# Graph attention on eight cores: the dst products of most batches move from VectorE to GpSimd

## The chip, the cores and the metric

The kernel runs on the 8 cores of one Trainium2 chip. Each core computes 1024 of the 8192 output rows, all cores run the same program on their own rows, and nothing is exchanged between them. The metric is the device time in microseconds of the slowest core. One run may be profiled; the profile shows the slowest core of that run.

## What is computed

One graph attention layer, a residual and a layer norm, in float32. x is 8192 x 256, adj an 8192 x 8192 matrix of zeros and ones with about 0.2% ones.

```python
h = x @ W.T
src = h @ a1
dst = h @ a2
e = leaky_relu(src[:, None] + dst[None, :], negative_slope=0.2)
e = where(adj == 0, -9e15, e)
attention = softmax(e, axis=1)
out = layernorm(x + attention @ h, axis=-1)
```

The kernel does not form h. It uses attention @ (x @ W.T) = (attention @ x) @ W.T, and dst = x @ (W.T a2), so a dst value of a node is the dot product of its row of x with one fixed vector of 256 numbers, `dst_vec`.

## The kernel before

**Tiling.** A core keeps its 1024 rows on the free axis. The 8192 nodes that the attention sums over lie on the partitions, in 64 blocks of 128. For each block b there is a tile `w` of 128 x 1024 attention weights (not yet normalised), and TensorE adds x(b) times w(b) to four PSUM banks `acc`. Blocks are grouped into 17 batches: batch 0 is blocks 0 and 1, batch 1 blocks 2 and 3, batch 2 blocks 4 to 7, and so on in fours.

**Two kinds of block.** A whole block takes TensorE 3.43 us in full float32, a split one 2.72 us with rounded operands (fp32r): 48 "split" blocks write w = w_hi + w_lo and x = x_hi + x_lo and make three cheap passes (w_hi x_hi, w_hi x_lo, w_lo x_hi; twelve matmuls of 512 columns, `pe_pass`). 16 "whole" blocks, 0, 2, 3, 7, 11, ... 55, use full float32 (`pe_whole_block`). From block 4 to 55 each group of four has three split blocks and a whole one; the last eight blocks are split.

**Who makes what.** For a block: VectorE makes `w` (L573) from the row part in PSUM, the node value `node_q` and the adjacency tile, and adds v times w to the row sums in PSUM (`vec_sums`, L607). ScalarE rounds w to `w_hi` (L497). GpSimd makes `w_lo` = w - w_hi (L416). For a batch: one engine multiplies the x blocks by `dst_vec`, elementwise, into a buffer `x_work` (`x_dst_product`, L298): this is the "dst product", 128 x 1024 for a batch of four blocks. ScalarE then sums each block of it to a dst value (L453, the "dot products"), and takes exponentials that give `node_q` and `node_v` (L458, L459). Later ScalarE scales x by node_v into the same buffer, or into `x_whole` for a whole block (L475), rounds it to `x_hi` (L482), and GpSimd makes `x_lo` (L305).

**Order and buffers.** There is no scheduler. Each engine runs its own list, and tables of block numbers say at which block of the loop an engine does a batch's step: `X_DST_AT` (the product on VectorE, behind that block's w), `DOTS_AT`, `SCALE_AT`, `X_HI_AT`. `w`, `w_hi` and `w_lo` have four buffers: the w of block b waits for w_lo of block b-4 (or, where that was whole, for TensorE), and w_hi and w_lo of block b wait for TensorE's block b-4. `x_work` has two buffers: the product of batch m waits for x_lo of batch m-2. At a split block at which VectorE has a product, GpSimd waits for that product ahead of its w_lo, so that the two don't run side by side. TensorE starts a split block when w_hi and x_lo are there, and waits for w_lo ahead of the third pass.

**Transfers.** SyncE issues every transfer, in one order: the first 8 adjacency tiles with the first parts of x between them, then one tile for each w made, and one part of x (8 blocks, 1 MB) with every fourth of them. x stays on chip. The part with blocks 8 to 15, which batches 3 and 4 need, is issued at 8.61 us.

**The end.** Behind block 63 come the row sums, the product with W.T, the residual and the layer norm. A second, general round exists for inputs outside a safe range; it isn't run here.

Of the kernel before, what the change touches and what calls it, by code (L numbers as in the profile page):

```python
# [57 lines left out]
BATCHES = len(BATCH_ENDS)  # L58
# [1 line left out]
WHOLE = (0, 2, *range(3, LAST_WHOLE + 1, 4))  # L60
PARTS = tuple(b for b in range(BLOCKS) if b not in WHOLE)
WHOLE_SLOTS = 3
FIRST_STEADY = 8


def first_block(m):
    return BATCH_ENDS[m - 1] if m else 0


SUMS_AT = {0: (), 1: (), 2: (0, 1), BLOCKS - 1: (BLOCKS - 2, BLOCKS - 1), **{b: (b - 1,) for b in range(3, BLOCKS - 1)}}  # L70
X_DST_AT = {2: 2, 5: 3, 8: 4, 10: 5, 14: 6, 17: 7}
DOTS_AT = {0: [(1, range(2))], 1: [(2, range(2))], 2: [(2, range(2, 4))], 5: [(3, range(2))], 6: [(3, range(2, 4))],
           8: [(4, range(2))], 9: [(4, range(2, 4))], 11: [(5, range(2))], 12: [(5, range(2, 4))],
           15: [(6, range(2)), (6, range(2, 4))], 18: [(7, range(2))], 19: [(7, range(2, 4))]}
SCALE_AT = {3: 2, 7: 3, 10: 4, 13: 5, 16: 6, 20: 7}
X_HI_AT = {3: 2, 7: 3, 11: 4, 14: 5, 18: 6, 22: 7}
for _m in range(FIRST_STEADY, BATCHES):
    X_DST_AT[first_block(_m) - 8] = _m
    DOTS_AT.setdefault(first_block(_m) - 7, []).append((_m, range(2)))
    DOTS_AT.setdefault(first_block(_m) - 5, []).append((_m, range(2, 4)))  # L80
    SCALE_AT[first_block(_m) - 4] = _m
    X_HI_AT[first_block(_m) - 2] = _m
WARM_UPS = 3
RING = 4
X_RING = 2 * QUAD
X_SLOTS = 2
POOL_DST = (1,)
VEC_DST = tuple(m for m in range(BATCHES) if m not in POOL_DST)
TAIL = 1
NORM_ENDS = [2, 4, 6, 8]  # L90
NORMS = len(NORM_ENDS)
# [13 lines left out]
def gat_kernel(nc, x_quads, adj, x_rows, x_rows_t, W_a, W_t, out):  # L105
# [3 lines left out]
    with ExitStack() as ctx:  # L109
        def sb(name, shape, dt=F32):  # L110
            return ctx.enter_context(nc.sbuf_tensor(name, shape, dt))

        def sem(name):
            return ctx.enter_context(nc.semaphore(name))
# [7 lines left out]
        x_lo = sb("x_lo", [P, X_RING, F], F32R)  # L122
        x_work = sb("x_work", [P, X_SLOTS, QUAD, F])
        x_whole = sb("x_whole", [P, WHOLE_SLOTS, F])
# [52 lines left out]
        x_dst_pool = sem("x_dst_pool")  # L177
        x_dst_vec = sem("x_dst_vec")
# [60 lines left out]
        def batch(m):  # L239

            return range(BATCH_ENDS[m - 1] if m else 0, BATCH_ENDS[m])
# [51 lines left out]
        def x_dst_product(eng, ops, made, m):

            eng.wait_ge(x_loaded[sum(end <= batch(m)[0] for end in X_ENDS)], 16)
            if m >= X_SLOTS:
                wait_work_used(eng, 0, m - X_SLOTS)
            ops.tensor_tensor(work(m), x_blocks(m), dst_vec[:, :].unsqueeze(1).broadcast_to([P, len(batch(m)), F]),  # L298
                              ALU.mult).then_inc(made, 1)

        def pool_x_lo(pool, r, m):

            pool.wait_ge(x_hi_ready, parted_before(r, m + 1))
            wait_x_place(pool, r, m)
            nc.gpsimd.tensor_tensor(x_place(x_lo, m), part_work(m), x_place(x_hi, m).bitcast(F32),  # L305
                                    ALU.subtract).then_inc(x_lo_ready, 1)

        def parts_made(r, b):

            return r * len(PARTS) + sum(n <= b for n in PARTS)  # L310
# [27 lines left out]
        def made_before(r, b, ring):  # L338

            return r * BLOCKS + b + 1 - ring  # L340
# [65 lines left out]
        def pool_round(pool, r):  # L406
            pool_x_lo(pool, r, 0)
            for b in range(BLOCKS):
                if b not in WHOLE:
                    pool.wait_ge(hi_ready, parts_made(r, b))  # L410
                    if r == 0 and b in X_DST_AT:

                        pool.wait_ge(x_dst_vec, VEC_DST.index(X_DST_AT[b]) + 1)
                    if made_before(r, b, RING) > 0:
                        pool.wait_ge(block_done, made_before(r, b, RING))
                    nc.gpsimd.tensor_tensor(w_lo[:, b % RING, :], w[:, b % RING, :],  # L416
                                            w_hi[:, b % RING, :].bitcast(F32), ALU.subtract).then_inc(lo_ready, 1)
                if b in X_HI_AT:
                    pool_x_lo(pool, r, X_HI_AT[b])

        def pool_residual(pool, r):
            pool.wait_ge(res_loaded, 16 * (r + 1))
            for t in ACT_TILES:
                wait_product_used(pool, r, t)
                nc.gpsimd.tensor_tensor(res[:, t, :], res[:, t, :], divided[:, ACT_TILES.index(t), :],  # L425
                                        ALU.add).then_inc(res_pool, 1)

        @block.gpsimd
        def _(pool):
            pool.wait_ge(dst_vec_ready, 1)  # L430
            for m in POOL_DST:
                x_dst_product(pool, nc.gpsimd, x_dst_pool, m)
            pool_round(pool, 0)
            pool_residual(pool, 0)
            pool.wait_ge(flag_ready, 1)
            flag = pool.value_load(unsafe[0:1, 0:1], min_val=0, max_val=1)
            with pool.If(flag > 0):
                pool.wait_ge(scan_done, 1)
                nc.gpsimd.partition_all_reduce(row_max, node_max[:, :], P,
                                               bass.bass_isa.ReduceOp.max).then_inc(max_ready, 1)  # L440
                pool_round(pool, 1)
                pool_residual(pool, 1)


        def act_dst(act, m, part):

            if m in POOL_DST:
                act.wait_ge(x_dst_pool, POOL_DST.index(m) + 1)
            else:
                act.wait_ge(x_dst_vec, VEC_DST.index(m) + 1)  # L450
            for k in part:
# [13 lines left out]
        def act_scale_x(act, r, m):  # L465

            if r == 0:
                act.wait_ge(node_ready, m + 1)
            elif m >= X_SLOTS:
                wait_work_used(act, r, m - X_SLOTS)  # L470
            for k, b in enumerate(batch(m)):
                if b in WHOLE:
                    wait_x_whole_free(act, r, b)
                to = scaled_x(m, k, b)
                last = nc.scalar.activation(to, x_sb[:, b, :], ACT.Copy, scale=node_v[:, b:b + 1])  # L475
            last.then_inc(x_scaled, 1)

        def act_x_hi(act, r, m):

            act.wait_ge(x_scaled, r * BATCHES + m + 1)  # L480
            wait_x_place(act, r, m)
            nc.scalar.copy(x_place(x_hi, m), part_work(m)).then_inc(x_hi_ready, 1)  # L482

        def act_round(act, r):
# [4 lines left out]
            for b in range(BLOCKS):  # L489
# [8 lines left out]

                if b in SCALE_AT:
                    act_scale_x(act, r, SCALE_AT[b])  # L500
                if b in X_HI_AT:
                    act_x_hi(act, r, X_HI_AT[b])
                if r == 0:
                    for m, part in DOTS_AT.get(b, ()):
                        act_dst(act, m, part)
# [62 lines left out]
        def vec_weights(dve, b):  # L568

            wait_nodes(dve, b)  # L570
            wait_adj(dve, 0, b)
            wait_w_free(dve, 0, b)
            nc.vector.scalar_tensor_tensor(w[:, b % RING, :], row_ps[:, :], node_q[:, b:b + 1],  # L573
                                           adj_block(b).bitcast(U32), ALU.max, ALU.min).then_inc(w_ready, 1)
# [43 lines left out]
        def vec_round(dve, r, link):  # L618
            for b in range(BLOCKS):
# [270 lines left out]
```

## Time and profile before

| | us |
|---|---|
| median of 3 runs | 225.43 (225.22 to 225.91) |
| the profiled execution | 225.25 |
| its span, first to last instruction, slowest core | 223.4 |
| spans of the 8 cores | 222.3 to 223.4 |
| TensorE busy | 210.4 (94%) |
| VectorE busy | 189.8 (85%) |
| GpSimd busy | 147.9 (66%) |
| ScalarE busy | 131.9 (59%) |

The span is what the trace covers; 1.85 us of the profiled execution lie outside of it. Busy shares are means over the whole span: the first 14 us and the last 17 us are start and end work, and between them lies the loop over the 64 blocks. TensorE's clock was granted in full through the loop. "Start to start" below is the distance from one instruction's start to the next one's on the same engine, which is less than the duration in the trace, as the end of one overlaps the next.

### The profile page before, as it was taken

How to read it: one execution, taken by the hardware profiler on the slowest of the kernel's cores; microseconds unless marked ns; L12 is line 12 of the kernel's file. 1: busy time of each engine (PE TensorE's matmuls, PEld its weight loads, DVE VectorE, ACT ScalarE, POOL GpSimd, SP SyncE). 2: the span in 40 equal slices, each digit the busy share in tenths (PEclk: the TensorE clock that was granted, in tenths of full speed). 3: DMA queues.
4: the chain of work that ended last, by engine and by line, in shares of the span. 5: the costliest groups of instructions: out<-in, count | busy, mean ns of one | idle time of the engine just before them, and what ended most of it. 6: DMA issues, size and time to landing. Idle time of an engine off the chain costs nothing.

```text
span 223.4 us, 2661 instructions; the slowest of 8 cores (222.3 to 223.4 us)
## 1 busy us (share of the span) xinstructions
PE 210.4 (94%) x780; PEld 146.2 (65%) x780; DVE 189.8 (85%) x195; ACT 131.9 (59%) x307; POOL 147.9 (66%) x72
## 2 busy tenths in 40 slices
PE   8899998999999999999999999999999999999940
PEld 7335365575857577676868585858585858888830
DVE  0167999999999898989898999989898999990581
ACT  2163748785953866666666666566666766451370
POOL 0034366977776788786969595959596999991210
PEclk9999999999999999999999999999999999999995
DMA  5999999999999999565656996647474610000033
GB/s 117 260 355 330 347 320 334 341 328 309 326 296 290 238 286 279 181 199 175 199 167 205 290 270 177 240 125 224 139 230 144 209 74 0 0 3 0 0 101 100
DMA packets 14789, 45.86 MB, mean 205 GB/s; under 512 B 1328, under 2 KB 3888, under 8 KB 14768
## 3 DMA queue, kind: packets, MB, share of 16 engines
q1 hardware_dynamic: 14768, 45.62, 65.4%
q14 instruction: 13, 0.11, 0.2%
q8 instruction: 8, 0.13, 0.2%
HBM read 44.57 MB, written 1.05 MB: 204 GB/s over the span
## 4 chain that ended last, share of the span: by engine, by line
PE 62%; DVE 11%; issue 9%; DMA 7%; SPq 4%; POOL 4%; ACT 1%; DVEq 0%; ACTq 0%; POOLq 0%
PE acc L752 43%; PE acc L766 15%; DMA adj_sb<-adj 7%; DVE sum_ps L607 5%; DVE x_work L298 4%; POOL w_lo L416 2%; SPq L346 2%; POOL x_lo L305 2%; SPq L354 1%; PE sum_ps L800 1%; ACT res L540 1%; PE row_ps L800 1%; PE sum_ps L816 1%; SPq L372 1%; DVE res L652 0%
## 5 line engine op out<-in xcount | busy, mean ns | idle before, releaser
L416 POOL TENSOR_TENSOR w_lo<-w,w_hi 128x1024 fp32r<-128x1024 f32 x48 | 114.7, 2403 | 35.3 <-ACT w_hi L497 25.7
L497 ACT CAST w_hi<-w 128x1024 fp32r<-128x1024 f32 x48 | 50.4, 1051 | 58.3 <-DVE w L573 58.1
L573 DVE SCALAR_TENSOR_TENSOR w<-row_ps,node_q,adj_sb 128x1024 f32<-128x1024 f32 x63 | 80.4, 1276 | 1.4 <-DMA adj_sb<-adj 1.4
L607 DVE SCALAR_TENSOR_TENSOR sum_ps<-w,node_v,sum_ps 128x1024 f32<-128x1024 f32 x63 | 80.5, 1278 | 0.2
L766 PE MATMUL acc<-w,x_whole 128*128 128x512 f32 x128 | 57.7, 593 | 0.7 <-DVE w L583 0.3
L752 PE MATMUL acc<-w_hi,x_hi 128*128 128x512 f32 x192 | 57.4, 420 | 0.0
L752 PE MATMUL acc<-w_lo,x_hi 128*128 128x512 f32 x192 | 52.8, 396 | 2.3 <-POOL w_lo L416 2.3
L752 PE MATMUL acc<-w_hi,x_lo 128*128 128x512 f32 x192 | 51.5, 389 | 0.0
L752 PEld LDWEIGHTS acc<-w_hi,x_hi 128*128 128x128 f32 x192 | 35.7, 188 | 14.2 <-issue 7.7
L752 PEld LDWEIGHTS acc<-w_lo,x_hi 128*128 128x128 f32 x192 | 35.3, 188 | 13.1 <-POOL w_lo L416 6.2
L766 PEld LDWEIGHTS acc<-w,x_whole 128*128 128x128 f32 x128 | 24.1, 189 | 26.4 <-issue 23.2
L752 PEld LDWEIGHTS acc<-w_hi,x_lo 128*128 128x128 f32 x192 | 36.0, 188 | 7.7
L305 POOL TENSOR_TENSOR x_lo<-x_work,x_hi 128x768 fp32r<-128x768 f32 (+2 forms) x16 | 30.3, 1894 | 7.4 <-ACT x_hi L482 7.4
L453 ACT ACTIVATE x_work<-x_work 128x256 f32<-128x256 f32 x64 | 26.0, 407 | 10.7 <-DVE x_work L298 10.0
L298 DVE TENSOR_TENSOR x_work<-x_sb,dst_vec 128x1024 f32<-128x1024 f32 (+1 forms) x16 | 24.1, 1506 | 8.4 <-POOL x_lo L305 6.5
L475 ACT ACTIVATE x_work<-x_sb,node_v 128x256 f32<-128x256 f32 x47 | 20.3, 496 | 0.1
L482 ACT CAST x_hi<-x_work 128x768 fp32r<-128x768 f32 (+2 forms) x16 | 13.3, 832 | 0.2
L453 ACT ACTIVATION_READ_ACCUMULATOR x_work<-x_work 128x1 f32 x64 | 12.0, 187 | 0.0
L298 POOL TENSOR_TENSOR x_work<-x_sb,dst_vec 128x512 f32<-128x512 f32 x1 | 1.3, 1266 | 13.6 <-DMA x_sb<-x_quads 13.6
L425 POOL TENSOR_TENSOR res<-res,divided 128x256 f32<-128x256 f32 x3 | 2.2, 727 | 9.4 <-ACT divided L534 9.4
L745 PE MATMUL row_ps<-rows_t,src_vec 128*128 128x512 f32 x8 | 5.9, 910 | 0.6 <-DMA rows_t<-x_rows_t 0.6
L475 ACT ACTIVATE x_whole<-x_sb,node_v 128x256 f32<-128x256 f32 x13 | 6.4, 493 | 0.0
(55 smaller groups left out, 70.6 us busy)
## 6 DMA issues: line engine op xcount, KB each, us to landing
adj_sb<-adj SPq DMA_DIRECT2D x64, 512.0 KB, 5.0
x_sb<-x_quads SPq DMA_DIRECT2D x7, 1024.0 KB, 14.3
rows_t<-x_rows_t SPq DMA_DIRECT2D x2, 512.0 KB, 7.7
res<-x_rows SPq DMA_DIRECT2D x1, 1024.0 KB, 8.5
out<-res SPq DMA_DIRECT2D x4, 256.0 KB, 3.2
x_sb<-x_quads SPq DMA_DIRECT2D x2, 256.0 KB, 8.9
x_sb<-x_quads SPq DMA_DIRECT2D x1, 512.0 KB, 10.3
w_a<-W_a SPq DMA_DIRECT2D x1, 258.0 KB, 2.7
```

The costliest lines, as they stand in the source:

```text
L298: ops.tensor_tensor(work(m), x_blocks(m), dst_vec[:, :].unsqueeze(1).broadcast_to([P, len(batch(m)), F]), ALU.mult).then_inc(made, 1)
L305: nc.gpsimd.tensor_tensor(x_place(x_lo, m), part_work(m), x_place(x_hi, m).bitcast(F32), ALU.subtract).then_inc(x_lo_ready, 1)
L416: nc.gpsimd.tensor_tensor(w_lo[:, b % RING, :], w[:, b % RING, :], w_hi[:, b % RING, :].bitcast(F32), ALU.subtract).then_inc(lo_ready, 1)
L453: last = nc.scalar.activation(work(m)[:, k, :], work(m)[:, k, :], ACT.Copy, accum_out=dst[:, b:b + 1])
L475: last = nc.scalar.activation(to, x_sb[:, b, :], ACT.Copy, scale=node_v[:, b:b + 1])
L482: nc.scalar.copy(x_place(x_hi, m), part_work(m)).then_inc(x_hi_ready, 1)
L497: nc.scalar.copy(w_hi[:, b % RING, :], w[:, b % RING, :]).then_inc(hi_ready, 1)
L573: nc.vector.scalar_tensor_tensor(w[:, b % RING, :], row_ps[:, :], node_q[:, b:b + 1], adj_block(b).bitcast(U32), ALU.max, ALU.min).then_in ...
L607: made = nc.vector.scalar_tensor_tensor(sum_ps[:, :], w[:, b % RING, :], v, sum_ps[:, :], ALU.mult, ALU.add)
L745: last = nc.tensor.matmul(row_ps[:, at], src_vec[:, k, 0:1].to_broadcast([P, P]), rows_t[:, k, at], start=(k == 0), stop=(k == FK - 1))
L752: last = nc.tensor.matmul(acc[:, h, f, :], x_part[:, b % X_RING, f * P:(f + 1) * P], w_part[:, b % RING, h * BANK:(h + 1) * BANK], start=F ...
L766: last = nc.tensor.matmul(acc[:, h, f, :], x_whole[:, WHOLE.index(b) % WHOLE_SLOTS, f * P:(f + 1) * P], w[:, b % RING, h * BANK:(h + 1) * ...
```

## The change

GpSimd makes the dst products of all batches but 0 and 2. It has its own table for them, `POOL_DST_AT`: the product of batch 3 at block 1, of batch 4 at block 3, of batch 5 at block 7, of batch 6 at block 11, and from batch 7 on at the block that lies nine ahead of the batch's first one, which is always a whole block, for which GpSimd makes no w_lo. VectorE keeps the products of batches 0 and 2 and has none from block 3 on. `x_work` has three buffers in place of two. ScalarE's tables move with it for batches 3 to 7, and the steady pattern starts at batch 7 in place of 8. GpSimd's wait for VectorE's product ahead of a w_lo is removed. (The general round has no dst products; the third buffer loosens its waits alone.)

```diff
-FIRST_STEADY = 8
+FIRST_STEADY = 7
-X_DST_AT = {2: 2, 5: 3, 8: 4, 10: 5, 14: 6, 17: 7}
-DOTS_AT = {0: [(1, range(2))], 1: [(2, range(2))], 2: [(2, range(2, 4))], 5: [(3, range(2))], 6: [(3, range(2, 4))],
...
+VEC_DST = (0, 2)
+X_DST_AT = {2: 2}
+POOL_DST_AT = {1: 3, 3: 4, 7: 5, 11: 6}
+DOTS_AT = {0: [(1, range(2))], 1: [(2, range(2))], 2: [(2, range(2, 4))], 4: [(3, range(2))], 5: [(3, range(2, 4))],
...
-    X_DST_AT[first_block(_m) - 8] = _m
+    POOL_DST_AT[first_block(_m) - 9] = _m
...
-X_SLOTS = 2
-POOL_DST = (1,)
-VEC_DST = tuple(m for m in range(BATCHES) if m not in POOL_DST)
+X_SLOTS = 3
+POOL_DST = tuple(m for m in range(BATCHES) if m not in VEC_DST)
...
-                    if r == 0 and b in X_DST_AT:
-
-                        pool.wait_ge(x_dst_vec, VEC_DST.index(X_DST_AT[b]) + 1)
...
                 if b in X_HI_AT:
                     pool_x_lo(pool, r, X_HI_AT[b])
+                if r == 0 and b in POOL_DST_AT:
+                    x_dst_product(pool, nc.gpsimd, x_dst_pool, POOL_DST_AT[b])
...
-            for m in POOL_DST:
-                x_dst_product(pool, nc.gpsimd, x_dst_pool, m)
+            x_dst_product(pool, nc.gpsimd, x_dst_pool, POOL_DST[0])
```

GpSimd's list, from the product of batch 1 to the w_lo of blocks 8 to 10, before:

```order
L298 TENSOR_TENSOR x_work<-x_sb,dst_vec 128x512
L305 TENSOR_TENSOR x_lo<-x_work,x_hi 128x256
L416 TENSOR_TENSOR w_lo<-w,w_hi 128x1024
L305 TENSOR_TENSOR x_lo<-x_work,x_hi 128x768
L416 TENSOR_TENSOR w_lo<-w,w_hi 128x1024 x3
L305 TENSOR_TENSOR x_lo<-x_work,x_hi 128x768
L416 TENSOR_TENSOR w_lo<-w,w_hi 128x1024 x3
```

The same stretch of GpSimd's list now (L299 is the product, L306 x_lo, L414 w_lo):

```order
L299 TENSOR_TENSOR x_work<-x_sb,dst_vec 128x512
L306 TENSOR_TENSOR x_lo<-x_work,x_hi 128x256
L414 TENSOR_TENSOR w_lo<-w,w_hi 128x1024
L299 TENSOR_TENSOR x_work<-x_sb,dst_vec 128x1024
L306 TENSOR_TENSOR x_lo<-x_work,x_hi 128x768
L299 TENSOR_TENSOR x_work<-x_sb,dst_vec 128x1024
L414 TENSOR_TENSOR w_lo<-w,w_hi 128x1024 x3
L306 TENSOR_TENSOR x_lo<-x_work,x_hi 128x768
L299 TENSOR_TENSOR x_work<-x_sb,dst_vec 128x1024
L414 TENSOR_TENSOR w_lo<-w,w_hi 128x1024 x3
```

Two products (batches 3 and 4) now stand on either side of x_lo of batch 2, ahead of the w_lo of block 4; from there one product stands behind each x_lo.

VectorE's list from the sum of block 2 to the w of block 8, before:

```order
L607 SCALAR_TENSOR_TENSOR sum_ps<-w,node_v,sum_ps 128x1024
L573 SCALAR_TENSOR_TENSOR w<-row_ps,node_q,adj_sb 128x1024
L607 SCALAR_TENSOR_TENSOR sum_ps<-w,node_v,sum_ps 128x1024
L573 SCALAR_TENSOR_TENSOR w<-row_ps,node_q,adj_sb 128x1024
L298 TENSOR_TENSOR x_work<-x_sb,dst_vec 128x1024
L607 SCALAR_TENSOR_TENSOR sum_ps<-w,node_v,sum_ps 128x1024
L573 SCALAR_TENSOR_TENSOR w<-row_ps,node_q,adj_sb 128x1024
L607 SCALAR_TENSOR_TENSOR sum_ps<-w,node_v,sum_ps 128x1024
L573 SCALAR_TENSOR_TENSOR w<-row_ps,node_q,adj_sb 128x1024
```

And now, from the same sum (L606 is the sum, L572 the w):

```order
L606 SCALAR_TENSOR_TENSOR sum_ps<-w,node_v,sum_ps 128x1024
L572 SCALAR_TENSOR_TENSOR w<-row_ps,node_q,adj_sb 128x1024
L606 SCALAR_TENSOR_TENSOR sum_ps<-w,node_v,sum_ps 128x1024
L572 SCALAR_TENSOR_TENSOR w<-row_ps,node_q,adj_sb 128x1024
L606 SCALAR_TENSOR_TENSOR sum_ps<-w,node_v,sum_ps 128x1024
L572 SCALAR_TENSOR_TENSOR w<-row_ps,node_q,adj_sb 128x1024
```

The product between the w of block 5 and the sum of block 4 is gone; w and sums alternate to the end of the loop.

## Rows read from the trace of the kernel before

**Rows 1.** The page: the span, and busy us (share) xinstructions of each engine.

```profile
span 223.4 us, 2661 instructions; the slowest of 8 cores (222.3 to 223.4 us)
...
PE 210.4 (94%) x780; PEld 146.2 (65%) x780; DVE 189.8 (85%) x195; ACT 131.9 (59%) x307; POOL 147.9 (66%) x72
```

**Rows 2.** The chain that ended last, loop's TensorE pieces: start us, us, what.

```profile
76.27 3.43 PE acc L766 x8
...
88.08 3.43 PE acc L766 x8
91.52 8.17 PE acc L752 x36
...
184.37 20.41 PE acc L752 x90
```

**Rows 3.** Timeline of TensorE: start us, us, engine, line, operation, count [idle before <-releaser].

```profile
31.02 1.20 PE L752 MATMUL acc<-w_lo,x_hi 128*128 128x512 f32 x4 [0.31 <-POOL w_lo L416]
32.05 1.07 PE L752 MATMUL acc<-w_hi,x_hi 128*128 128x512 f32 x4
...
39.09 3.60 PE L766 MATMUL acc<-w,x_whole 128*128 128x512 f32 x8
...
76.11 3.60 PE L766 MATMUL acc<-w,x_whole 128*128 128x512 f32 x8
...
81.39 1.08 PE L752 MATMUL acc<-w_lo,x_hi 128*128 128x512 f32 x4
```

**Rows 4.** Timeline of VectorE (DVE) at blocks 2 to 9.

```profile
19.90 1.35 DVE L298 TENSOR_TENSOR x_work<-x_sb,dst_vec 128x1024 f32<-128x1024 f32 x1
...
28.52 1.28 DVE L573 SCALAR_TENSOR_TENSOR w<-row_ps,node_q,adj_sb 128x1024 f32<-128x1024 f32 x1
29.71 2.34 DVE L298 TENSOR_TENSOR x_work<-x_sb,dst_vec 128x1024 f32<-128x1024 f32 x1
...
39.12 1.21 DVE L298 TENSOR_TENSOR x_work<-x_sb,dst_vec 128x1024 f32<-128x1024 f32 x1
```

**Rows 5.** Timeline of GpSimd (POOL): blocks 1 to 8, and the last five blocks.

```profile
17.76 2.40 POOL L416 TENSOR_TENSOR w_lo<-w,w_hi 128x1024 fp32r<-128x1024 f32 x1 [1.79 <-ACT w_hi L497]
26.09 1.82 POOL L305 TENSOR_TENSOR x_lo<-x_work,x_hi 128x768 fp32r<-128x768 f32 x1 [5.93 <-ACT x_hi L482]
28.57 2.40 POOL L416 TENSOR_TENSOR w_lo<-w,w_hi 128x1024 fp32r<-128x1024 f32 x1 [0.66 <-ACT w_hi L497]
32.18 2.39 POOL L416 TENSOR_TENSOR w_lo<-w,w_hi 128x1024 fp32r<-128x1024 f32 x1 [1.22 <-issue]
...
39.44 2.58 POOL L305 TENSOR_TENSOR x_lo<-x_work,x_hi 128x768 fp32r<-128x768 f32 x1 [1.44 <-ACT x_hi L482]
...
190.34 11.88 POOL L416 TENSOR_TENSOR w_lo<-w,w_hi 128x1024 fp32r<-128x1024 f32 x5
```

**Rows 6.** Groups by form: names, shapes, xcount | busy us, mean ns | idle before.

```profile
L497 ACT CAST w_hi<-w 128x1024 fp32r<-128x1024 f32 x48 | 50.4, 1051 | 58.3 <-DVE w L573 58.1
...
L453 ACT ACTIVATE x_work<-x_work 128x256 f32<-128x256 f32 x64 | 26.0, 407 | 10.7 <-DVE x_work L298 10.0 <-POOL x_work L298 0.7
...
L298 DVE TENSOR_TENSOR x_work<-x_sb,dst_vec 128x1024 f32<-128x1024 f32 x15 | 23.4, 1560 | 6.5 <-POOL x_lo L305 6.5
...
L298 POOL TENSOR_TENSOR x_work<-x_sb,dst_vec 128x512 f32<-128x512 f32 x1 | 1.3, 1266 | 13.6 <-DMA x_sb<-x_quads 13.6
```

**Rows 7.** SyncE's issue of x 8..15; KB, us to landing: cores 3, 7, 4; blocks 16..23.

```profile
8.61 0.44 SPq L354 DMA_DIRECT2D x_sb<-x_quads  x1
...
x_sb<-x_quads SPq DMA_DIRECT2D x1, 1024.0 KB, 15.5
...
x_sb<-x_quads SPq DMA_DIRECT2D x1, 1024.0 KB, 14.8
...
x_sb<-x_quads SPq DMA_DIRECT2D x1, 1024.0 KB, 15.9
...
x_sb<-x_quads SPq DMA_DIRECT2D x1, 1024.0 KB, 18.7
```

More of the change, by code:

```diff
@@ L70 @@
 SUMS_AT = {0: (), 1: (), 2: (0, 1), BLOCKS - 1: (BLOCKS - 2, BLOCKS - 1), **{b: (b - 1,) for b in range(3, BLOCKS - 1)}}
-X_DST_AT = {2: 2, 5: 3, 8: 4, 10: 5, 14: 6, 17: 7}
-DOTS_AT = {0: [(1, range(2))], 1: [(2, range(2))], 2: [(2, range(2, 4))], 5: [(3, range(2))], 6: [(3, range(2, 4))],
[L73 to L76, printed above, removed]
+VEC_DST = (0, 2)
+X_DST_AT = {2: 2}
+POOL_DST_AT = {1: 3, 3: 4, 7: 5, 11: 6}
+DOTS_AT = {0: [(1, range(2))], 1: [(2, range(2))], 2: [(2, range(2, 4))], 4: [(3, range(2))], 5: [(3, range(2, 4))],
+           6: [(4, range(2))], 7: [(4, range(2, 4))], 9: [(5, range(2))], 11: [(5, range(2, 4))],
+           13: [(6, range(2))], 15: [(6, range(2, 4))]}
+SCALE_AT = {3: 2, 6: 3, 8: 4, 12: 5, 16: 6}
+X_HI_AT = {3: 2, 6: 3, 10: 4, 14: 5, 18: 6}
 for _m in range(FIRST_STEADY, BATCHES):
-    X_DST_AT[first_block(_m) - 8] = _m
+    POOL_DST_AT[first_block(_m) - 9] = _m
     DOTS_AT.setdefault(first_block(_m) - 7, []).append((_m, range(2)))
```

## The prediction

> **What bounds the kernel now.** I read the page first: TensorE is busy for 94% of the span, VectorE for 85%, GpSimd for 66% [rows 1]. A busy share of 94% does not say where the missing part is, so next comes the chain of the work that ended last. From 76.27 us to the end of the main loop it is TensorE alone, at 8.17 us for three split blocks and 3.43 us for a whole one, 11.60 us for a group of four, and the last 7.5 blocks run at the same 2.72 us each [rows 2]. No edit that leaves TensorE's work alone can gain there. What can be won lies before 76 us. The timeline of TensorE gives it in one subtraction: block 7 starts at 39.09 and block 19 at 76.11, 37.02 us for three groups that need 3 x 11.60 = 34.80; 2.2 us were lost. A further 0.2 us goes between block 19 and block 23, 88.08 - 76.27 = 11.81 us where 11.60 are needed [rows 2, 3]. The releaser named at these waits is GpSimd's w_lo. But GpSimd was idle before many of its w_lo; it is waiting itself, for VectorE. VectorE is without a gap there: a w or a sum costs 1.19 us from start to start (the w at 28.52, the next instruction at 29.71), so four blocks need 9.5 us, and the dst product between them took 2.34 us at 29.71, since it started while GpSimd's w_lo (28.57 to 30.97) was still running [rows 4, 5]. 9.5 + 2.3 = 11.8 us is more than TensorE's 11.60. So in this stretch VectorE, with the two engines in each other's way, is the bound.
>
> **Part 1: VectorE loses its products from batch 3 on.** Fourteen instructions go, 1.56 us each in the mean [rows 6]. In the stretch up to block 19 VectorE then needs 9.5 us for a group against TensorE's 11.60 and runs ahead until the four buffers of w stop it. Everything that TensorE lost from block 7 to block 23, 2.2 + 0.2 = 2.4 us, can go. After block 23 the change on VectorE is worth nothing, for TensorE covers it already. Also gone: GpSimd's wait for VectorE's product ahead of a w_lo (1.22 us ahead of the one at 32.18) [rows 5]; it lay beside TensorE's work or in the same 2.4 us.
>
> **Part 2: GpSimd gets fourteen products of 1024 columns.** None of that width stands in this trace on GpSimd. The nearest rows: the same product with 512 columns, 1.27 us; w_lo with 1024 columns and also two fp32 inputs, five in 11.88 us, 2.38 each. Twice the first is 2.53, and the second is the low end; I take 2.40, close to w_lo, since half of the fixed part of the short one counts double in 2.53. A group of four then costs GpSimd 3 x 2.38 + 1.82 (x_lo) + 2.40 = 11.36 us, at most 11.49 [rows 5, 6]. That is under TensorE's 11.60, but by 0.24 us only: GpSimd will be 98% busy in the middle of the loop, and lateness that it brings in is worked off slowly.
>
> The trace puts such a two-input operation at 2.38 us on GpSimd and at 1.21 us on VectorE undisturbed (39.12) [rows 4, 5]. The Trainium skill, "GPSIMD Engine Reference", section 4.1, states this ratio (about 2x slower) as a reason to leave elementwise work on VectorE; an estimate from its figure of section 3.1 (4497 ns for 2048 columns) would be 2.25 us for our product and 11.2 us for a group. Row and page agree, and by either the group stays under TensorE's, which is the only comparison that matters while GpSimd has slack.
>
> **Part 3: the order on GpSimd at blocks 1 and 3.** Here the change costs something. Ahead of w_lo of block 4 GpSimd now runs product 3, x_lo of batch 2 and product 4. I step this through with the rows. w_lo of block 1 ends at 20.16. Product 3 needs the part of x with blocks 8 to 15: issued at 8.61, it landed 15.5 us later, at 24.1 [rows 7]. So product 3 runs 24.15 to 26.55, half a microsecond past 26.09, where x_lo of batch 2 started before [rows 5]. Then x_lo to 28.37, product 4 to 30.77, w_lo of block 4 to 33.15. TensorE took w_lo of block 4 at 31.02 before, 0.05 us behind GpSimd's end; now at 33.20, 2.2 us later [rows 3, 5]. From there it needs 1.03 us to the start of block 5 (31.02 to 32.05) and 2 x 2.72 for blocks 5 and 6: block 7 at 39.67, against 39.09. In between GpSimd delivers w_lo of block 5 at 35.53 (wanted at 33.20 + 1.03 + two thirds of 2.72 = 36.05) and of block 6 at 37.91 (wanted at 38.77), so the two waits of before at these blocks are gone, and the 2.2 us shrink to a net cost of 0.6. Next: x_lo of batch 3 to 39.73, product 5 to 42.13, w_lo of block 8 to 44.51. TensorE wants that one 5.28 us behind the start of block 7 (as 76.11 to 81.39), at 44.95 [rows 3]. Slack 0.4 us, and 0.24 more in each group after.
>
> VectorE meanwhile: w of block 5 starts at 28.52, and without the product each further w 2 x 1.19 us later, so w of block 8 is done at 36.9 and of block 9 at 39.3 [rows 4], long before GpSimd asks. ScalarE: its dot products of batch 5 wait for product 5 until 42.13, with w_hi of block 10 queued behind them; two of them and the cast take 2 x 0.41 + 1.05 [rows 6], so that one is done at about 44.1 (with the short reads of the sums between), and GpSimd takes it at 46.9. Covered by nearly 3 us. The third x_work buffer makes this order possible and has no time of its own; FIRST_STEADY, SCALE_AT and X_HI_AT shift ScalarE's scaling by a block, into gaps. The DMA queue issues the same transfers.
>
> **Sum.** Gains 2.4, cost 0.6: -1.8 us. The profiled execution took 225.25 us with a span of 223.4, so 1.85 us lie around it; it becomes 221.6 + 1.85 = 223.4. The median of the three runs is 225.43, 0.18 above the profiled one; I forecast 223.5, a gain of 0.8%.
>
> **Bounds.** The landing of that part of x took 14.8 us on core 7 and 15.9 on core 4, the ends of the eight [rows 7]; where it lands before 23.7 the wait is hidden behind x_hi, the cost of Part 3 falls to 0.1 and the time to 223.0. A product of 2.53 adds 2 x 0.13 at the start: 223.8.
>
> **Rivals.**
> 1. The transfer is late (slower). Product 3 stands ahead of x_lo of batch 2 and w_lo of block 4, so every microsecond that this part of x lands after 24.1 goes one for one into TensorE's path. The next part took 18.7 us [rows 7]; with that, 27.3, the time is 223.5 + 3.2 = 226.7. It turns into a loss from 1.9 us late on and is measurable from 2.6. For it: the queues are full in this stretch. Against: the eight cores lie within 1.1 us. Chance 0.05.
> 2. GpSimd becomes the bound. From a product of 2.64 us on, its group is above 11.60, over the eleven groups from block 8 to 52. x_lo at 39.44, beside a VectorE product, took 2.58 us and not 1.82 [rows 5]; if the new products were held up by those 0.76 us as well (3.16), a group took 12.12: 11 x 0.52 - 0.4 + 2 x 0.76 = +6.8, 230.3 us; the gain is used up from 2.8 on. Against: only one VectorE product, of batch 2, is left beside GpSimd's stream. What remains on VectorE, w and sums, ran beside w_lo without a delay to either (w at 28.52 beside w_lo at 28.57) [rows 4, 5]. The Trainium skill, "SBUF — State Buffer", section "SBUF: two separate sides", calls the port pair of these two engines an exclusive lock for VectorE operations with two SBUF inputs; the 2.34 us row agrees, and w and the sums have one input in PSUM. Chance 0.05.
> 3. The gain does not arrive. Another queue, ScalarE with dot products ahead of w_hi, or the ring of w, replaces VectorE as what is late by a microsecond or so around blocks 8 to 16, where GpSimd's slack is 0.4 to 1 us. 224.3 to 225.5. The stepping above found no such place, but it rests on sums of rows. Chance 0.18.
> 4. A clash at block 2: if product 3 could start at 20.1, VectorE's product of batch 2 (19.90) would be shut out until 22.5, and x_hi and block 4 with it, +2.4 us: 225.9. It needs the transfer 4 us earlier than seen. Chance 0.02.
>
> **Chances.** Forecast (222.8 to 224.3) 0.70; the others as above. What a measurement can tell from no change here is about 0.3%, 0.7 us, so "same" is 224.75 to 226.1. Faster: 0.70 and half of rival 3, 0.79. Same: the other half, rival 4 and the milder ends of 1 and 2, 0.13. Slower: 0.08. The range of 8 in 10 reaches into rival 3: 222.8 to 225.1.
>
> **What would show it.** After: block 7 starts within 0.5 us of 39.7; no wait of TensorE from block 5 to the end; block 19 near 74.5; the GpSimd products at 2.4 us; GpSimd's start of x_lo of batch 2 late by about half a microsecond, behind product 3 that waits for the transfer; VectorE idle for about 2 us in each group behind the ring of w. The forecast is wrong if TensorE still waits for w_lo beyond block 8, or if w_lo of block 4 comes later than 34.

## The result, and the profile after

| | before | after |
|---|---|---|
| median of 20 runs each, on the same chip, us | 225.83 | 225.12 |
| ratio, with its 95% interval | | 0.9961 (0.9946 to 0.9976) |
| the profiled execution, us | 225.25 | 224.76 |
| its span, us | 223.4 | 222.7 |
| spans of the 8 cores, us | 222.3 to 223.4 | 219.6 to 222.7 |

(The ratios leave out disturbed runs, so they are not quite the quotients of the medians.) The change makes the kernel 0.4% faster, where 0.8% was forecast. 223.5 us was forecast and 225.12 came, just above the range's end of 225.1. What stands out in the table is the last row: before, the eight cores ended within 1.1 us of each other; now they are spread over 3.1 us, and the fastest core, at 219.6, is better than the span of 221.6 that was forecast for the slowest.

From the page of the kernel after: span, busy times, the clock in 40 slices, and three of the costliest groups (busy us, mean ns of one, idle before and what ended most of it).

```profile
span 222.7 us, 2660 instructions; the slowest of 8 cores (219.6 to 222.7 us)
PE 208.9 (94%) x780; PEld 147.7 (66%) x780; DVE 169.3 (76%) x181; ACT 130.5 (59%) x307; POOL 178.9 (80%) x86
...
PEclk9999996999999999999999999999999999999995
...
L414 POOL TENSOR_TENSOR w_lo<-w,w_hi 128x1024 fp32r<-128x1024 f32 x48 | 113.6, 2402 | 3.8 <-ACT w_hi L496 3.3
L572 DVE SCALAR_TENSOR_TENSOR w<-row_ps,node_q,adj_sb 128x1024 f32<-128x1024 f32 x63 | 80.6, 1279 | 27.1 <-ACT node_v L458 15.8
```

Against [rows 1], VectorE fell from 85% to 76% and GpSimd rose from 66% to 80%, as the work was moved. VectorE is now idle ahead of its w for 27.1 us in all: it is no longer the bound. The new thing is one digit: the clock has a 6 in its seventh slice (33.4 to 39.0 us), in the middle of the loop.

The chain of waits of the kernel after (start, length, what; the same view as [rows 2]):

```profile
8.31 15.14 DMA x_sb<-x_quads
23.53 2.38 POOL x_work L299
...
30.38 2.37 POOL w_lo L414
32.79 8.24 PE acc L751 x28
41.03 3.43 PE acc L765 x8
44.47 8.17 PE acc L751 x36
...
75.85 3.43 PE acc L765 x8
```

The step that was seen ahead is there: transfer, product of batch 3, x_lo, product of batch 4, w_lo of block 4. From 32.79 on the chain is TensorE alone. But it goes through only 28 matmuls in 8.24 us from 32.79 on (the last third of block 4, and blocks 5 and 6), where 36 take 8.17 from 44.47 on.

TensorE's timeline shows why. First core 1, the slowest (start, duration, line, names, shapes, count, idle before):

```profile
28.79 1.17 PE L751 MATMUL acc<-w_hi,x_hi 128*128 128x512 f32 x4
...
32.79 1.31 PE L751 MATMUL acc<-w_lo,x_hi 128*128 128x512 f32 x4 [1.92 <-POOL w_lo L414]
33.90 1.91 PE L751 MATMUL acc<-w_hi,x_hi 128*128 128x512 f32 x4
35.61 1.79 PE L751 MATMUL acc<-w_hi,x_lo 128*128 128x512 f32 x4
...
40.87 3.59 PE L765 MATMUL acc<-w,x_whole 128*128 128x512 f32 x8
...
75.69 3.59 PE L765 MATMUL acc<-w,x_whole 128*128 128x512 f32 x8
...
87.30 3.59 PE L765 MATMUL acc<-w,x_whole 128*128 128x512 f32 x8
```

And the same place on core 4 of the same execution:

```profile
28.91 1.17 PE L751 MATMUL acc<-w_hi,x_hi 128*128 128x512 f32 x4
...
32.91 1.20 PE L751 MATMUL acc<-w_lo,x_hi 128*128 128x512 f32 x4 [1.92 <-POOL w_lo L414]
33.95 1.08 PE L751 MATMUL acc<-w_hi,x_hi 128*128 128x512 f32 x4
34.87 1.07 PE L751 MATMUL acc<-w_hi,x_lo 128*128 128x512 f32 x4
...
39.40 3.59 PE L765 MATMUL acc<-w,x_whole 128*128 128x512 f32 x8
```

Both cores wait 1.92 us for their w_lo of block 4, and start block 4 and its last third within 0.12 us of each other. Behind the wait the four matmuls take 1.08 us on core 4 and up to 1.91 us on core 1. Core 1 reaches block 7 after 12.08 us (28.79 to 40.87), core 4 after 10.49.

The windows view of core 1 (the stretch and its length, the busy times of PE, PEld, DVE, ACT and POOL with their counts, then the granted clock, DMA share, GB/s) says what differs:

```profile
33.00:34.00 1.00, 1.00 (x5) 0.76 (x5) 1.00 (x2) 1.00 (x3) 1.00 (x1) 0.86 0.96 328
34.00:35.00 1.00, 1.00 (x4) 0.81 (x3) 1.00 (x2) 1.00 (x3) 1.00 (x1) 0.50 0.95 340
35.00:36.00 1.00, 1.00 (x3) 0.74 (x3) 1.00 (x2) 0.97 (x3) 1.00 (x2) 0.50 1.05 344
36.00:37.00 1.00, 1.00 (x4) 0.77 (x3) 1.00 (x1) 1.00 (x6) 1.00 (x1) 0.50 1.17 348
37.00:38.00 1.00, 1.00 (x6) 0.84 (x5) 1.00 (x2) 0.97 (x7) 1.00 (x2) 0.93 0.83 270
```

The granted clock is at 0.50, the 1.2 GHz level, for more than three microseconds and goes back to 2.4 GHz during the next one. On core 4 it reads 1.00 in these windows. The same over all cores, from 28 to 42 us, with the start of block 7:

| core | 0 | 1 | 2 | 3 | 4 | 5 | 6 | 7 |
|---|---|---|---|---|---|---|---|---|
| clock, 28 to 42 us, after | 0.88 | 0.88 | 1.00 | 0.88 | 1.00 | 0.88 | 0.88 | 1.00 |
| start of block 7, after, us | 41.01 | 40.87 | 38.34 | 40.83 | 39.40 | 41.12 | 41.13 | 38.98 |
| start of block 7, before, us | 38.98 | 38.38 | 39.23 | 39.09 | 38.60 | 38.20 | 39.00 | 39.32 |

Before, the clock is 1.00 there on all eight; the wait at block 4 was 0.3 us [rows 3]. Now five cores of eight fall. The time of the kernel is that of its slowest core, so one fall is enough. The rows are of one execution out of the 20; that the others have such falls too is not shown by rows, but runs 2 and 3 below, without the fall, gain about its size in their medians.

This makes the account of the slowest core, after (core 1) against before (core 3):

| stretch | before | after | difference |
|---|---|---|---|
| start of block 4 | 28.63 | 28.79 | +0.16 |
| block 4 to block 7 | 10.46 | 12.08 | +1.62 |
| block 7 to block 23 | 48.83 | 46.43 | -2.40 |
| sum | | | -0.62 |

The spans differ by -0.7. The 2.40 us are gained as forecast (2.4), and two thirds of them are paid out again between 33 and 38 us. The other 0.1 us lies outside of these stretches.

### The profile page after: what moved, and what is told of

Its sections match the earlier page's. It is cut to its first block, busy times and chain, and to the rows that moved or that the text cites. A ratio compares the mean times of both kernels' runs of the same rounds, so it can differ in the third digit from the quotient of the medians.

```text
span 222.7 us, 2660 instructions; the slowest of 8 cores (219.6 to 222.7 us)
## 1 busy us (share of the span) xinstructions
PE 208.9 (94%) x780; PEld 147.7 (66%) x780; DVE 169.3 (76%) x181; ACT 130.5 (59%) x307; POOL 178.9 (80%) x86
## 4 chain that ended last, share of the span: by engine, by line
PE 80%; DMA 7%; SPq 3%; POOL 2%; issue 2%; DVE 1%; ACT 1%; ACTq 0%; DVEq 0%; POOLq 0%
PE acc L751 58%; PE acc L765 20%; DMA x_sb<-x_quads 7%; POOL x_work L299 1%; SPq L347 1%; PE sum_ps L799 1%; SPq L355 1%; POOL w_lo L414 1%; ACT res L539 1%; PE row_ps L799 1%; PE sum_ps L815 1%; SPq L373 1%; DVE res L651 0%; DVE bn L679 0%; DVE res L642 0%
## 5 line engine op out<-in xcount | busy, mean ns | idle before, releaser
L414 POOL TENSOR_TENSOR w_lo<-w,w_hi 128x1024 fp32r<-128x1024 f32 x48 | 113.6, 2402 | 3.8 <-ACT w_hi L496 3.3
L572 DVE SCALAR_TENSOR_TENSOR w<-row_ps,node_q,adj_sb 128x1024 f32<-128x1024 f32 x63 | 80.6, 1279 | 27.1 <-ACT node_v L458 15.8
L606 DVE SCALAR_TENSOR_TENSOR sum_ps<-w,node_v,sum_ps 128x1024 f32<-128x1024 f32 x63 | 80.6, 1279 | 0.2
L751 PE MATMUL acc<-w_hi,x_hi 128*128 128x512 f32 x192 | 58.0, 423 | 0.0
L751 PE MATMUL acc<-w_lo,x_hi 128*128 128x512 f32 x192 | 51.8, 391 | 2.2 <-POOL w_lo L414 2.2
L751 PE MATMUL acc<-w_hi,x_lo 128*128 128x512 f32 x192 | 52.2, 393 | 0.0
L299 POOL TENSOR_TENSOR x_work<-x_sb,dst_vec 128x1024 f32<-128x1024 f32 (+1 forms) x15 | 35.3, 2356 | 17.0 <-DMA x_sb<-x_quads 17.0
L751 PEld LDWEIGHTS acc<-w_hi,x_hi 128*128 128x128 f32 x192 | 36.3, 190 | 14.0 <-issue 7.4
L751 PEld LDWEIGHTS acc<-w_lo,x_hi 128*128 128x128 f32 x192 | 36.0, 188 | 10.5 <-POOL w_lo L414 3.1
L765 PEld LDWEIGHTS acc<-w,x_whole 128*128 128x128 f32 x128 | 24.1, 189 | 27.0 <-issue 24.6
L751 PEld LDWEIGHTS acc<-w_hi,x_lo 128*128 128x128 f32 x192 | 36.6, 191 | 7.8
L306 POOL TENSOR_TENSOR x_lo<-x_work,x_hi 128x768 fp32r<-128x768 f32 (+2 forms) x16 | 29.8, 1863 | 1.5 <-ACT x_hi L481 1.5
L514 ACT COPY w<-acc 128x1024 f32<-128x1024 f32 x2 | 2.0, 1012 | 6.6 <-PE acc L751 6.6
L744 PE MATMUL row_ps<-rows_t,src_vec 128*128 128x512 f32 x8 | 4.9, 751 | 0.9 <-DMA rows_t<-x_rows_t 0.9
```

The lines of the kernel that those rows point to most:

```text
L606: made = nc.vector.scalar_tensor_tensor(sum_ps[:, :], w[:, b % RING, :], v, sum_ps[:, :], ALU.mult, ALU.add)
L744: last = nc.tensor.matmul(row_ps[:, at], src_vec[:, k, 0:1].to_broadcast([P, P]), rows_t[:, k, at], start=(k == 0), stop=(k == FK - 1))
L751: last = nc.tensor.matmul(acc[:, h, f, :], x_part[:, b % X_RING, f * P:(f + 1) * P], w_part[:, b % RING, h * BANK:(h + 1) * BANK], start=F ...
L765: last = nc.tensor.matmul(acc[:, h, f, :], x_whole[:, WHOLE.index(b) % WHOLE_SLOTS, f * P:(f + 1) * P], w[:, b % RING, h * BANK:(h + 1) * ...
```

## The experiments

The theory: the product of batch 4, which stands ahead of w_lo of block 4 on GpSimd, opens a wait of 1.9 us, and what costs is not the wait (with the later waits that it replaces it comes out even: block 4 to block 7 takes 10.49 us on core 4, 10.46 before) but the clock behind it. The main rival: the late w_lo costs by itself, and the fall of the clock only goes with it. Each run below was timed in five rounds against the kernel before on its own chip (the first four on one chip, before 226.22 us; the last four on another, before 225.69 us), so ratios are compared, not times.

**1. VectorE makes the product of batch 4 as well, behind the w of block 5.**

```diff
-VEC_DST = (0, 2)
-X_DST_AT = {2: 2}
-POOL_DST_AT = {1: 3, 3: 4, 7: 5, 11: 6}
+VEC_DST = (0, 2, 4)
+X_DST_AT = {2: 2, 5: 4}
+POOL_DST_AT = {1: 3, 7: 5, 11: 6}
```

> The changed kernel with one product given back: VectorE makes that of batch 4, behind the w of block 5, so GpSimd has a single product (batch 3) ahead of the w_lo of block 4. Theory (the 1.9 us that TensorE idles ahead of the w_lo pass of block 4 cost twice, once as a wait and once because its granted clock falls to half for some 3.4 us behind it): no idle time over 0.5 us from block 4 on, no clock below 1.0 between 30 and 40 us on any core, block 7 starts near 37.2 us, span near 219, time 221.3. Rival A (the fall comes from the load of all engines together, not from idling): the clock falls all the same, time near 222.8. Rival B (the port): VectorE's product is shut out by a GpSimd that never pauses, for 4.8 us or more, and w of block 6 and 7 come late: time 222.5 to 224.

Measured: 224.53 us, ratio 0.9916 (0.9882 to 0.9949). The clock is 1.00 from 28 to 42 us on all eight cores. But block 4 to block 7 takes 10.46 us, as before the change, with waits of 0.30, 0.33 and 0.32 us at blocks 4, 5 and 6, and block 7 starts at 39.73 us on the slowest core (38.2 to 39.7 on the eight) where about 37.2 was expected. Block 7 to block 11 takes 12.04 us, 0.4 more than in the kernel after. The timeline of the profiled core, one row each of VectorE, GpSimd and TensorE:

```profile
30.34 2.33 DVE L299 TENSOR_TENSOR x_work<-x_sb,dst_vec 128x1024 f32<-128x1024 f32 x1
...
29.20 5.74 POOL L414 TENSOR_TENSOR w_lo<-w,w_hi 128x1024 fp32r<-128x1024 f32 x2 [0.66 <-ACT w_hi L496]
...
39.73 2.74 PE L765 MATMUL acc<-w,x_whole 128*128 128x512 f32 x6
```

The product starts beside a w_lo and takes 2.33 us on VectorE, the pair of w_lo takes 5.74 us where two take 4.8, and both delays hit blocks 5 and 6 while TensorE has no stock of w. So the clock stays up and the expected size is missed, as in rival B of the expectation (two engines holding each other up), but with a product of 2.33 us and not 4.8. The gain over the kernel after is small by the ratios, whose intervals just touch (0.9949 and 0.9946). The product's place turns out to matter; runs 6 to 8 take that up.

**2 and 3. After, with matmuls into the gap.** Two fp32 matmuls, or one, of 512 columns with a tile of zeros as weights stand ahead of TensorE's wait for w_lo of block 4. They add zero to the accumulator and change nothing on GpSimd.

```diff
...
+            if r == 0 and b == 4:
+                for f in range(2):
+                    nc.tensor.matmul(acc[:, 0, f, :], zeros[:, :], w_hi[:, b % RING, 0:BANK].bitcast(F32),
+                                     start=False, stop=False)
             pe.wait_ge(lo_ready, n)
```

> The changed kernel, with two more matmuls of 512 columns in full float32 by a tile of zeros (0.86 us each, adding zero to the sums) issued by TensorE ahead of its wait for the w_lo of block 4. They fill 1.7 of the 1.9 us and move nothing else. Theory (idling makes the clock fall): no core shows a clock below 1.0 between 30 and 40 us, block 7 starts near 39.4 on all cores, time 1.5 us under the changed kernel, 223.5. Rival A (load makes it fall): unchanged or worse, 225.1 and more.

> As the run with two filling matmuls, but one: TensorE idles about 1.1 us ahead of the w_lo pass of block 4. Theory: the clock falls on fewer cores than with 1.9 us, or on none; time between 223.5 and 225.1. Rival A: 225.1.

Measured: 223.92 us, ratio 0.9888 (0.9853 to 0.9924) with two; 223.69 us, ratio 0.9871 (0.9839 to 0.9903) with one. In both profiles the clock is 1.00 from 28 to 42 us on all eight cores. TensorE's timeline with one (it appears as two passes):

```profile
31.08 1.02 PE L786 MATMUL acc<-w_hi,zeros 128*128 128x512 f32 x2
33.17 1.19 PE L753 MATMUL acc<-w_lo,x_hi 128*128 128x512 f32 x4 [1.07 <-POOL w_lo L415]
34.21 1.08 PE L753 MATMUL acc<-w_hi,x_hi 128*128 128x512 f32 x4
...
39.66 3.60 PE L767 MATMUL acc<-w,x_whole 128*128 128x512 f32 x8
```

The w_lo comes as late as in the kernel after (33.17 here, 32.79 there), TensorE does more work than there, and the kernel is faster; from block 4 (29.16) to block 7 it takes 10.50 us, as core 4 of the kernel after does without a fall (10.49). So the rival is out: the late w_lo is still there and costs next to nothing, and what the fillers take away is the fall. The gain over the kernel after is 0.7% to 0.9% by the ratios (1.6 to 2.0 us), and 1.2 to 1.4 us by the medians, which are of two chips, and the account above puts the fall at 1.6.

**4. Before, with the wait alone.** VectorE keeps all its products; GpSimd makes one spare product, which nobody reads, ahead of w_lo of block 4.

```diff
...
+                if r == 0 and b == 3:
+                    nc.gpsimd.tensor_tensor(spare[:, :, :], x_blocks(2),
+                                            dst_vec[:, :].unsqueeze(1).broadcast_to([P, QUAD, F]), ALU.mult)
```

> The kernel before, with one more product of 1024 columns by GpSimd, into a spare tile, ahead of the w_lo of block 4; all products stay with VectorE. TensorE idles about 2.2 us at block 4. Theory: the clock falls to half on some of the cores between 31 and 37 us, as in the changed kernel. The time moves little, since VectorE is the bound from block 8 to 19 and takes the delay up: 225.8 to 226.5. Rival A (the fall needs the changed kernel's fuller GpSimd and VectorE): the clock stays at 1.0.

Measured: 226.41 us, ratio 1.0009 (0.9986 to 1.0032). The wait is longer than expected, 2.9 us and not 2.2. One row of TensorE on core 2:

```profile
34.62 2.08 PE L756 MATMUL acc<-w_lo,x_hi 128*128 128x512 f32 x4 [2.89 <-POOL w_lo L417]
```

Seven cores of eight fall (clock 0.88 or 0.76 from 28 to 42 us), core 1 does not, behind a wait of 2.88 us. Block 7 starts at 41.7 to 43.4 us on the seven and at 39.52 on core 1. So the wait brings the fall without anything else of the change. The time does not move, because the lateness is taken up later: with block 7 late by several microseconds, VectorE has w in stock, and block 7 to block 19 takes 34.82 us, the 3 x 11.60 of an unhindered TensorE, where it was 37.02 [rows 3]. Core 1, the least late, takes 35.23 (39.52 to 74.75), so it has 0.4 us of waits left. There is a limit to this: from the start of block 3 to that of block 23 the five cores with 0.88 take 62.7 to 63.0 us, as in the kernel before (62.7 to 62.8), but the two with 0.76, whose clock is down about twice as long, take 64.1 and 64.2. A loss ahead of a stage that another engine bounds is cheap as long as it is no larger than what that stage loses anyway, here 2.4 us. The change took that cover away along with the bound, which is why the same fall costs it its full size.

**5. After, with the product of batch 4 two blocks later on GpSimd.**

```diff
-POOL_DST_AT = {1: 3, 3: 4, 7: 5, 11: 6}
+POOL_DST_AT = {1: 3, 5: 4, 7: 5, 11: 6}
```

> The changed kernel with GpSimd's product of batch 4 at block 5 in place of 3: behind the w_lo of blocks 4 and 5, ahead of that of block 6. GpSimd does the same work and is as late by block 7; only TensorE's idle time is parted, some 0.3 us at block 4 and 1.2 to 1.4 us at block 6 in place of 1.9 us at block 4. Theory (a gap of 1.9 us makes the clock fall, one of 1.3 does not, as with one filling matmul): no clock below 1.0 behind the start on any core, block 7 near 39.3, time 1.3 us under the changed kernel, ratio to before 0.988 to 0.990. Rival A (what counts is the idle time of the stretch, not of one gap): the clock falls on some cores and the ratio stays near 0.996.

Measured: 224.21 us, ratio 0.9916 (0.9892 to 0.9941). TensorE, core 0:

```profile
32.22 1.19 PE L751 MATMUL acc<-w_lo,x_hi 128*128 128x512 f32 x4 [0.31 <-POOL w_lo L414]
...
39.33 1.20 PE L751 MATMUL acc<-w_lo,x_hi 128*128 128x512 f32 x4 [1.37 <-POOL w_lo L414]
```

The wait moves to block 6 and shrinks to 1.37 us, and the clock stays at 1.00 on all eight cores. GpSimd has as much to do as in the kernel after, so the gain over it (0.9916 against 0.9961) comes from the order alone. It gains less than the expected 0.988 to 0.990, since block 7 to block 11 takes 11.92 us on this core (40.37 to 52.29) instead of 11.60: w_lo of block 8 is late by 0.3.

**6. VectorE makes the product of batch 4 at block 6**, one block later than in run 1, with ScalarE's two pairs of dot products of it at block 7.

```diff
-VEC_DST = (0, 2)
-X_DST_AT = {2: 2}
-POOL_DST_AT = {1: 3, 3: 4, 7: 5, 11: 6}
+VEC_DST = (0, 2, 4)
+X_DST_AT = {2: 2, 6: 4}
+POOL_DST_AT = {1: 3, 7: 5, 11: 6}
...
-           6: [(4, range(2))], 7: [(4, range(2, 4))], 9: [(5, range(2))], 11: [(5, range(2, 4))],
+           7: [(4, range(2)), (4, range(2, 4))], 9: [(5, range(2))], 11: [(5, range(2, 4))],
```

> Batch 4's product is VectorE's, as in the run with it at block 5, but behind the w of block 6, a block later (its dot products all at block 7). There the w of block 6 no longer waits behind it, which cost 2.2 us from block 4 to 7 in that run and in the kernel before. Theory: block 4 to block 7 takes 8.6 to 9 us in place of 10.5, a wait of about 0.6 us is left at block 8, no clock below 1.0; ratio 0.982 to 0.985. Rival B (the port: GpSimd's w_lo of block 6 and the rest stand 1.1 us later for it, and TensorE waits for that instead): ratio 0.989 to 0.992, as at block 5.

Measured: 222.67 us, ratio 0.9849 (0.9826 to 0.9872), faster than both kernels. From the page:

```profile
span 220.7 us, 2660 instructions; the slowest of 8 cores (218.0 to 220.7 us)
```

The timeline of core 0, one row each of VectorE, GpSimd and TensorE:

```profile
32.40 2.35 DVE L299 TENSOR_TENSOR x_work<-x_sb,dst_vec 128x1024 f32<-128x1024 f32 x1
...
28.87 8.15 POOL L414 TENSOR_TENSOR w_lo<-w,w_hi 128x1024 fp32r<-128x1024 f32 x3 [0.58 <-ACT w_hi L496]
...
38.10 3.60 PE L765 MATMUL acc<-w,x_whole 128*128 128x512 f32 x8
```

Block 4 (28.93) to block 7 takes 9.17 us: 1.3 less than before the change, 2.9 less than core 1 after, and a little more than the 8.6 to 9 that were expected. The product clashes with w_lo here too (three w_lo in 8.15 us instead of 7.1), but the w of blocks 5 and 6 are made by then. What is left of it shows at block 8, whose w_lo is still late: block 7 to block 11 takes 11.94 us. After block 11 the groups of four take 11.60.

**7 and 8. VectorE makes the product of batch 5 too, at block 10; or that of batch 4 at block 7.** Both diffs are against run 6.

```diff
-VEC_DST = (0, 2, 4)
-X_DST_AT = {2: 2, 6: 4}
-POOL_DST_AT = {1: 3, 7: 5, 11: 6}
+VEC_DST = (0, 2, 4, 5)
+X_DST_AT = {2: 2, 6: 4, 10: 5}
+POOL_DST_AT = {1: 3, 11: 6}
...
-           7: [(4, range(2)), (4, range(2, 4))], 9: [(5, range(2))], 11: [(5, range(2, 4))],
+           7: [(4, range(2)), (4, range(2, 4))], 11: [(5, range(2)), (5, range(2, 4))],
```

> As the run with batch 4 on VectorE at block 6, and batch 5 on VectorE too, at block 10; GpSimd begins its steady products with batch 6. Theory: GpSimd is 2.4 us earlier at block 8, so the wait there goes as well, and VectorE, 2 us ahead per group, hides its second product: ratio 0.978 to 0.983, the best of all. Rival B (port): the second product holds w_lo of block 8 or 9 up by 1.1 us, ratio as without it.

```diff
-X_DST_AT = {2: 2, 6: 4}
+X_DST_AT = {2: 2, 7: 4}
```

> As the run with batch 4 on VectorE at block 6, but at block 7, behind the w of that block. The product ends at about 37, so the w of block 8 is done at 39.4 and its w_hi at 40.5, about when TensorE wants it. Theory: as at block 6, or 0.5 us slower where w_hi of block 8 or GpSimd's x_lo, held up by the port, comes late; ratio 0.982 to 0.987.

Measured: 223.01 us, ratio 0.9855 (0.9825 to 0.9885) for run 7, and 222.89 us, ratio 0.9849 (0.9824 to 0.9875) for run 8. Both lie within the interval of run 6. In run 7 block 7 to 11 and block 11 to 15 take 11.97 and 11.96 us (38.93, 50.90, 62.86), so the second product on VectorE brings small waits of its own (0.3 to 0.4 us in each of these groups) where a ratio of 0.978 to 0.983 was expected. The second product gains nothing that can be measured, and block 6 or 7 for the first makes no such difference either.

## Why the prediction missed

- **What bounds the kernel, and Part 1 (gain 2.4 us): right.** Block 7 to block 23 went from 48.83 to 46.43 us, -2.40. VectorE stands idle for about 2 us in a group, as said (1.61, 1.98 and 1.97 us in the first three):

```profile
56.28 1.28 DVE L572 SCALAR_TENSOR_TENSOR w<-row_ps,node_q,adj_sb 128x1024 f32<-128x1024 f32 x1 [1.98 <-PE acc L765]
```

- **Part 2 (product 2.40 us, group of four 11.36): right.** GpSimd's timeline (core 1):

```profile
23.53 2.38 POOL L299 TENSOR_TENSOR x_work<-x_sb,dst_vec 128x1024 f32<-128x1024 f32 x1 [3.20 <-DMA x_sb<-x_quads]
26.25 1.82 POOL L306 TENSOR_TENSOR x_lo<-x_work,x_hi 128x768 fp32r<-128x768 f32 x1 [0.35 <-ACT x_hi L481]
28.02 2.40 POOL L299 TENSOR_TENSOR x_work<-x_sb,dst_vec 128x1024 f32<-128x1024 f32 x1
30.38 7.08 POOL L414 TENSOR_TENSOR w_lo<-w,w_hi 128x1024 fp32r<-128x1024 f32 x3
37.41 1.86 POOL L306 TENSOR_TENSOR x_lo<-x_work,x_hi 128x768 fp32r<-128x768 f32 x1
39.22 2.43 POOL L299 TENSOR_TENSOR x_work<-x_sb,dst_vec 128x1024 f32<-128x1024 f32 x1
41.60 7.10 POOL L414 TENSOR_TENSOR w_lo<-w,w_hi 128x1024 fp32r<-128x1024 f32 x3
```

  From 30.38 to 41.60 it is a whole group, three w_lo, x_lo and a product: 11.22 us, under TensorE's 11.60 with a little more slack than the forecast had.
- **Part 3, the order on GpSimd: right, and a little better than forecast.** The part of x landed at 23.5, not 24.1, so product 3 was done before x_lo of batch 2 was wanted (it started at 26.25, against 26.09 before and 26.55 by the forecast), and TensorE took w_lo of block 4 at 32.79, not 33.20. This is the good end of the bounds, at which the text put the time at 223.0.
- **Part 3, what follows on TensorE: this step failed.** The text went on from that w_lo with "1.03 us to the start of block 5 (31.02 to 32.05) and 2 x 2.72 for blocks 5 and 6". Both are durations from a stretch in which the granted clock was 1.00. The 1.92 us of idle time in front of them were priced as a delay alone; that the clock might not stay at 1.00 behind them is no term, no rival and no bound. From that w_lo to block 7 this makes 6.47 us. On the three cores without a fall it took 6.47 to 6.49 us (32.91 to 39.40 on core 4), and block 7 came at 38.34, 39.40 and 38.98 for a forecast of 39.67, block 19 on core 4 at 74.22 for 74.5. On the other five it took 8.08 to 8.12 us (32.79 to 40.87 on core 1), 1.6 too long: block 7 started at 40.8 to 41.1, outside of the 0.5 us around 39.7 that the forecast gave as its sign, and one of those cores sets the time. With the 0.1 us of cost of the good end in place of 0.6, and the fall of 1.6, the sum is -2.4 + 0.1 + 1.6 = -0.7 where -1.8 was forecast; -0.7 was measured.
- **Rivals.** None of the four is what happened. Rival 3 has the right number, 224.3 to 225.5, by another mechanism, and the range reached up to 225.1 on its account alone, so it is luck that 225.12 lies so close to the range's end. No queue or ring took VectorE's place, and from block 5 to the end of the loop TensorE's timeline shows no wait. Rival 2 did not come, the products on GpSimd ran undisturbed; rival 1 neither, and rival 4's early transfer was not seen.

The clue was in the prediction's own stepping: it says that w_lo of block 4 comes 2.2 us later while TensorE has nothing else. What the granted clock does behind such a gap was the question to put. The loop of before has no wait over 0.6 us from block 4 on, but its start does, on cores that the prediction did not read. On core 2 of the kernel before TensorE waits 1.74 us for a transfer and then goes on at half the clock:

```profile
7.92 5.41 PE L745 MATMUL row_ps<-rows_t,src_vec 128*128 128x512 f32 x8 [1.74 <-DMA rows_t<-x_rows_t]
...
8.00:9.00 1.00, 1.00 (x2) 0.48 (x3) 0.00 (x0) 0.00 (x0) 0.00 (x0) 0.50 0.70 225
9.00:10.00 1.00, 1.00 (x3) 0.48 (x2) 0.04 (x1) 0.00 (x0) 0.00 (x0) 0.50 1.09 352
10.00:11.00 1.00, 1.00 (x2) 0.10 (x1) 0.65 (x1) 0.25 (x1) 0.00 (x0) 0.50 0.93 297
11.00:12.00 1.00, 1.00 (x3) 0.42 (x3) 0.00 (x0) 0.97 (x7) 0.00 (x0) 0.83 0.90 348
```

Core 4 falls in the same place behind a wait of 1.14 us; core 7, with one of 1.35, and the five others stay at 1.00. These rows put core 2 at the 1.2 GHz level for some 3.4 us (three whole microseconds and a third of the next). At half the clock half of that time is lost, so an estimate of the price is 1.7 us on a core where it happens. Added to the forecast, 223.5 + 1.7 = 225.2, it would have been a rival with the right mechanism, and a range that allowed for it would have reached beyond 225.1.

The Trainium skill, "TensorE: Matmul & The Clock Gate", section "HAM oscillation — how this bites in real kernels", tells of a kernel whose TensorE waits for a transfer between bursts and starts each next burst at the lower clock. The rows above agree in kind. They show it for a single wait of 1.92 us for another engine's output, on five of eight cores, with one difference: on core 1 after, the fall comes about a microsecond after the work has gone on.

## What to carry to other kernels

- When a change makes TensorE wait longer at one place, even if later waits vanish in exchange, price the matmuls behind it at half the clock as well as at the full one, and look at every core: the slowest of eight sets the time.
- A long wait can be split by the order of the engine that causes it (run 5), filled with a matmul that adds zero (runs 2 and 3) or taken away by giving one operation to an engine that has just become free (run 6); compare these before the whole load is moved from one engine to the other.
- Where an operation holds up another engine, its place counts as much as its length: the same VectorE product cost 1.3 us of the gain at block 5 (10.46 us from block 4 to 7 against 9.17) and under 0.4 us at block 6 (block 7 to 11 in 11.94 for 11.60).

## What the runs showed of the hardware

- **The clock can fall behind a single wait, and not on every core.** The longest wait on TensorE from block 4 to block 6, and on how many cores the granted clock fell between 28 and 42 us in the profiled execution:

| run | longest wait, us | cores with a fall, of 8 |
|---|---|---|
| run 1 | 0.3 | 0 |
| before | 0.6 | 0 |
| runs 2, 6, 7 and 8 | 0.6 at most | 0 |
| run 3 (one matmul in the gap) | 1.3 | 0 |
| run 5 | 1.4 | 0 |
| after | 1.92 to 1.96 | 5 |
| run 4 | 2.9 | 7 |

  Nothing between 1.4 and 1.9 us was tried here. The length of the wait is not all that decides. Cores 3 and 7 waited 1.94 us alike in the kernel after, and core 3 fell while core 7 did not. At the start of the kernel before, a wait of 1.14 us had a fall behind it and one of 1.35 had none; ahead of block 0, core 4 of run 2 waited 2.29 us and fell, and core 7 of run 6 waited 2.43 us and did not. So the table gives no safe length, and what decides was not tried. On core 1 the fall lasted more than three microseconds, over which the matmuls took up to 1.91 us for four instead of 1.08, and came in the midst of the work behind the wait, not at its start (the four at 32.79 still took 1.31).
- **A product on VectorE and a w_lo on GpSimd hold each other up.** A product beside a w_lo took 2.33 to 2.35 us in runs 1 and 6 against 1.21 undisturbed [rows 4], and w_lo lost about as much: 5.74 for 4.8 in run 1, 8.15 for 7.1 in run 6. In the kernel after, where VectorE has only w and sums in this stretch, w_lo keeps its 2.36 from start to start. This agrees with the exclusive lock that the Trainium skill, "SBUF — State Buffer", section "SBUF: two separate sides", tells of and rival 2 of the prediction cites.
